# Layers 1 to 3 of a four-layer network on one core: a new order of the expert layer, constant products in TensorE's queue, and work of the second feed-forward layer on ScalarE

## The edit

In phase 1 the norm of the next group moves from experts 5 to 7 to experts 0, 1 and 4, its transposes and its gate one expert ahead, `qc` from experts 2 to 5 to experts 5, 6, 8 and 9, and in the first group the splitting of weights (`w`) two experts back. Two waits and one place in SyncE's queue of transfers change with it. `keep_going` puts 4 to 10 products of two constants, each 128 x 128 by 128 x 512 in bf16, into a bank that the stage opens and then overwrites, ahead of that stage's own waits. In phase 3 the squares (`kact`), the scaling of x by mu (into xk and xr, which get two buffers each), the norm of the output that the last group of phase 2 left, and the norm of the next group's x go to ScalarE; VectorE adds the shifted part and applies the norm's gain and offset; GpSimd's `diff` and, in phase 3, its `affine` stages go. The order of phase 3 is new.

```diff
-            if part == "first" and AHEAD + e < NE0:
-                order.append(("w", AHEAD + e))
+            if part == "first" and 2 <= e < 2 + NE0 - AHEAD:
+                order.append(("w", AHEAD + e - 2))
             order += hidden(e + 3)
-            if 2 <= e < 6:
-                order.append(("qc", e - 2))
-            if 5 <= e < 5 + len(dve):
-                order.append(dve[e - 5])
+            if e in (5, 6, 8, 9):
+                order.append(("qc", (5, 6, 8, 9).index(e)))
+            if e in (0, 1, 4):
+                order.append(dve[(0, 1, 4).index(e)])
+            if 10 <= e < 7 + len(dve):
+                order.append(dve[e - 7])
+            if e == 7:
+                order += pe[0:2]
             if e == 8:
-                order += pe[0:2]
-            if e == 9:
                 order += pe[2:]
-            if following == 1 and 10 <= e < 10 + GATES[1]:
-                order.append(("gate", e - 10))
+            if following == 1 and 9 <= e < 9 + GATES[1]:
+                order.append(("gate", e - 9))
             if following == 1 and e == 10 + GATES[1]:
                 order.append(("ct",))
...
     if phase == 3:
-        more = part != "last"
-        ln = [("ln", 0), ("ln", 1), ("ln", 2)]
+        ln = [("ln", k) for k in range(3)]
         tail = [("tail", k, 0) for k in range(8)]
-        affine = [("affine", k, half, 0) for k in range(4) for half in range(2)]
+        k, r, vv = ([(name, 0), (name, 1)] for name in ("k", "r", "vv"))
+        k += [("kact",)]
         if part == "first":
-            return (tail[0:2] + [("k", 0), ("k", 1)] + turned(3) + tail[2:3] + [("diff",)] + affine
-                    + [("r", 0), ("r", 1), ("kact",), ("mix",)] + ln + [("vv", 0), ("vv", 1)])
+            return (k + tail[0:2] + turned(3) + r + [("mix",)] + tail[2:3] + [("norm",)] + ln[0:2] + vv + ln[2:3] + tail[3:4])
         if part == "second":
-            return ([("k", 0), ("k", 1)] + turned(3) + [("diff",)] + tail[3:8] + [("r", 0), ("r", 1), ("kact",), ("mix",)]
-                    + [("vv", 0), ("vv", 1), ("oqt", 0), ("woq", 0, 0), ("woq", 1, 0)] + ln)
-        return ([("ln", 0), ("ln", 1)] * more + [("k", 0), ("k", 1)] + turned(3) * more + [("diff",)] * more
-                + [("r", 0), ("r", 1), ("kact",)] + [("ln", 2)] * more + [("mix",)] * more + [("vv", 0), ("vv", 1)])
+            return (k + tail[4:5] + turned(3) + tail[5:7] + r + [("mix",)] + tail[7:8] + [("oqt", 0)] + vv + [("woq", 0, 0), ("woq", 1, 0)] + ln)
+        if part == "loop":
+            return k + r + turned(3) + vv[0:1] + [("mix",)] + vv[1:2] + ln
+        return k + r + vv
...
-        xr = work_q[:, 0:KT * GT].rearrange("p (k n) -> p k n", k=KT)
-        xk = work_q[:, 1024:1024 + KT * GT].rearrange("p (k n) -> p k n", k=KT)
-        diff = work_v[:, 2048:2048 + KT * GT].rearrange("p (k n) -> p k n", k=KT)
+        xr, xk = ([w_attn[:, (2 + 2 * parity_ + j) * 1024:(3 + 2 * parity_ + j) * 1024].rearrange("p (k n) -> p k n", k=KT)
+                   for parity_ in range(2)] for j in range(2))
...
+        one_less = csm[:, 0:2, 0:KT]
+        shift, shift_t = csm[:, 2, :], csm[:, 3, :]
...
+        def side_of(st, n):
+            return ({"first": 0, "second": 1, "loop": 0, "last": 1}[st.part] + n) % 2
...
                 coefficients(0, st.a("ct") + 1)
                 spread_pair(0, 0)
                 spread_pair(0, 1)
+                sp.wait_ge(spread_in[0], 16)
+                sp.wait_ge(spread_in[1], 16)
...
                         spread_pair(i, two)
-                        if two == 4 and i + 1 < NG:
+                        if two == 7 and i + 1 < NG:
...
-                    elif stage == "diff":
-                        v = lambda z: z[:, :, :].rearrange("p k (b n) -> p (k b) n", b=GB)
-                        pool.wait_ge(a_done, st.a("xt", 1, 1) + 1)
-                        pool.tensor_tensor(v(diff)[:, :, 1:P], v(xnT)[:, :, 1:P], v(xnT)[:, :, 0:P - 1], ALU.subtract
-                                           ).then_inc(diff_ready, 1)
...
+            def keep_going(bank, times):
+                for _ in range(times):
+                    pe.matmul(bank[:, :], identb[:, :], causal[:, :, :], start=True, stop=True, skip_group_check=True)
...
                         kt, _ = at
                         bank = open_a(st, *key)
                         if kt == 0:
+                            if ph == 3 or (ph, st.part) == (2, "last"):
+                                keep_going(bank, 10)
                             pe.wait_ge(xn_ready, st.normalised())
...
-                        bank = open_a(st, *key)[:, :].bitcast(BF16).rearrange("p (k n) -> p k n", k=KT)
+                        whole = open_a(st, *key)
+                        keep_going(whole, 6)
...
                         b, n = at
                         bank = open_a(st, *key)
+                        keep_going(bank, 6)
                         if b == 0:
                             pe.wait_ge(a_done, st.a_drained("cqt", n))
                         product(bank[:, 0:D], [(xqT[:, kt, b * P:(b + 1) * P], wq1[:, kt, :]) for kt in range(KT)]
...
                         b, n = at
                         bank = open_d(st, *key)
+                        if st.part == "last":
+                            keep_going(bank, 4)
                         pe.wait_ge(a_done, st.a_drained("av", b, n))
                         for r in range(4):
...
                         b, n = at
                         bank = open_a(st, *key)
+                        keep_going(bank, 6)
                         pe.wait_ge(d_done, st.d_drained("kv", b, n))
                         pe.wait_ge(a_done, st.a_drained("q", b, n))
...
-                        bank = open_a(st, *key)[:, :].bitcast(BF16).rearrange("p (k n) -> p k n", k=KT)
+                        whole = open_a(st, *key)
+                        keep_going(whole, 10)
+                        bank = whole[:, :].bitcast(BF16).rearrange("p (k n) -> p k n", k=KT)
...
                         if f == 0:
+                            keep_going(bank, 10)
                             pe.wait_ge(mix_ready, st.i + 1)
...
+                        if half == 0:
+                            keep_going(bank, 10)
                         pe.wait_ge(kact_ready, st.i + 1)
...
+                    elif stage == "kact":
+                        act.wait_ge(a_done, st.a("k", 1) + 1)
+                        act.activation(kact[:, :, :], krelu[:, :, :], ACT.Square).then_inc(kact_ready, 1)
+                    elif stage == "mix":
+                        act.wait_ge(a_done, st.a("xt", 1, 1) + 1)
+                        for kt in range(KT):
+                            for j, z in ((1, xk), (0, xr)):
+                                ins = act.activation(z[side_of(st, 1)][:, kt, :], xnT[:, kt, :], ACT.Copy,
+                                                     scale=cols[:, j, kt:kt + 1])
+                            ins.then_inc(mix_scaled, 1)
+                    elif stage == "norm":
+                        act.wait_ge(tail_rstd, NG)
+                        for b in range(GB):
+                            ins = act.activation(o_norm[:, b, :], o_tok[:, b, :], ACT.Identity,
+                                                 scale=rstdt[:, b:b + 1], bias=shift_t[:, b:b + 1])
+                        ins.then_inc(tail_normed, 1)
+                    elif (stage, *at) == ("ln", 2) and ph == 3:
+                        act.wait_ge(shift_ready, st.i + 1)
+                        for b in range(GB):
+                            ins = act.activation(xn[:, b, :], x[:, st.normed, b, :], ACT.Identity,
+                                                 scale=rstd[:, b:b + 1], bias=shift[:, b:b + 1])
+                        ins.then_inc(xn_ready, 1)
...
-                            if ph in (3, 5, 7):
+                            if ph in (5, 7):
                                 dve.wait_ge(a_full, st.a("xt", 1, 1) + 1)
                             if ("ln", 1, *at[1:]) in st.seg.roots:
                                 refined(st, ("ln", 1, *at[1:]), rstd, nv[:, :], na_[:, :])
-                            for b in range(GB):
+                            if ph == 3:
+                                stt(shift, mv[:, :, 0], -1.0, rstd, ALU.mult, ALU.mult).then_inc(shift_ready, 1)
+                            for b in range(0 if ph == 3 else GB):
                                 ins = ts(xn[:, b, :], x[:, group, b, :], mv[:, b, 0:1], rstd[:, b:b + 1],
                                          ALU.subtract, ALU.mult)
                             if quantised(st):
                                 dve.drain()
-                            else:
+                            elif ph != 3:
...
+                            if ph == 3:
+                                stt(shift_t, mvt[:, :, 0], -1.0, rstdt, ALU.mult, ALU.mult)
                             dve.drain().then_inc(tail_rstd, 1)
                         elif k == 3:
```

(39 more changed lines are left out.)

## The program it belongs to

```python
# first feed-forward part: gate (softmax, best 4 of 16 within 2 of 4 groups), then
h1 = jnp.einsum('td,edi->tei', xt, w1)
h3 = jnp.einsum('td,edi->tei', xt, w3)
a = jax.nn.silu(h1) * h3
y = jnp.einsum('tei,eid,te->td', a, w2, c)
z = jax.nn.silu(xt @ ws1) * (xt @ ws3) @ ws2
...
# second attention: q, k, v = bit_linear(...); softmax; out
out = (out - mu) * jax.lax.rsqrt(var + LN_EPS) * ln_gamma + ln_beta
return bit_linear(out, wo)      # rms norm, rounding to 8 bits, product
...
# second feed-forward part
x_prev = jnp.concatenate([jnp.zeros((B, 1, C), x.dtype), x[:, :-1, :]], axis=1)
xr = mu_r * x + (1.0 - mu_r) * x_prev
xk = mu_k * x + (1.0 - mu_k) * x_prev
r = jax.nn.sigmoid(jnp.einsum('btc,dc->btd', xr, W_r))
k_act = jnp.square(jax.nn.relu(jnp.einsum('btc,dc->btd', xk, W_k)))
out = r * jnp.einsum('btc,dc->btd', k_act, W_v)
```

## The kernel as it stood

| what | value |
|---|---|
| device time, median of 3 runs | 1547.59 us (1544.02 to 1547.70) |
| profiled execution | 1551.23 us, span 1549.5 us |
| PE busy | 1337.2 us (86%), weight loads 1123.8 us |
| DVE busy | 935.4 us (60%) |
| ACT busy | 580.1 us (37%) |
| POOL busy | 478.5 us (31%) |
| mean granted TensorE clock | 0.913 of full speed |
| chain of waits | PE 36%, issue 32%, DVE 14%, POOL and its queue 10% |

### Its profile

How to read it: one execution, slowest core, us unless ns; L and a number is a source line. 1 busy time by engine, 2 the same in 40 slices (tenths; PEclk the granted TensorE clock), 3 DMA queues, 4 the chain that set the end, 5 groups by cost and what they waited for, 6 DMA issues and landing times.

```text
span 1549.5 us, 30602 instructions
## 1 busy us (share of the span) xinstructions
PE 1337.2 (86%) x11514; PEld 1123.8 (73%) x11538; DVE 935.4 (60%) x2077; ACT 580.1 (37%) x1043; POOL 478.5 (31%) x553
## 2 busy tenths in 40 slices
PE   5899999998769989899886776589998889987997
PEld 4677787877658878778665654368887677766997
DVE  5763828377485665567468765856565355543774
ACT  3261624326333232322254542125552265542222
POOL 0260524328362322323425542311110031110332
PEclk9899999999889999999877866899998999996998
DMA  5100000020310112111310000000000000000000
GB/s 197 55 2 1 15 0 14 1 89 1 123 65 27 48 55 69 54 47 63 113 60 2 1 1 1 0 1 16 27 14 1 0 15 15 14 1 1 14 14 28
DMA packets 20412, 48.88 MB, mean 32 GB/s; under 512 B 4760, under 2 KB 11680, under 8 KB 19040
## 3 DMA queue, kind: packets, MB, share of 16 engines
q1 hardware_dynamic: 20320, 47.64, 8.8%
HBM read 45.40 MB, written 2.23 MB: 31 GB/s over the span
## 4 chain that ended last, share of the span: by engine, by line
PE 36%; issue 32%; DVE 14%; POOLq 5%; POOL 5%; ACT 3%; DVEq 3%; DMA 1%; SPq 0%; ACTq 0%
PE s_pair L970 6%; PE d_bank L970 6%; PE a_bank L970 5%; PE t_pair L970 3%; PE t_pair L1249 2%; PE s_pair L1249 2%; PE s_pair L1089 2%; POOLq L928 2%; PE d_bank L1089 2%; DVE work_q L1880 1%; DVE xn L1704 1%; POOLq L828 1%; PE t_pair L1133 1%; DVE work_k L1889 1%; PE s_pair L1125 1%
## 5 line engine op out<-in xcount | busy, mean ns | idle before, releaser
L1779 DVE TENSOR_REDUCE cmxs<-s_pair 128x8 f32<-128x1024 f32 x96 | 117.2, 1220 | 66.9 <-PE s_pair L1125 65.6
L1133 PE MATMUL t_pair<-work_q,work_k 32*128 32x128 f32 x1536 | 154.6, 320 | 0.0
L1125 PE MATMUL s_pair<-work_k,work_q 32*128 32x256 f32 x768 | 118.7, 430 | 35.5 <-DVE cmxs L1779 18.6
L842 POOL TENSOR_TENSOR work_k_r<-work_k,work_k_r 128x512 fp32r<-128x512 f32 x56 | 74.3, 1327 | 187.7 <-ACT work_k_r L1516 187.7
L1133 PEld LDWEIGHTS t_pair<-work_q,work_k 32*128 32x128 f32 x1536 | 129.6, 207 | 2.3
L1125 PEld LDWEIGHTS s_pair<-work_k,work_q 32*128 32x128 f32 x768 | 76.9, 204 | 51.4 <-issue 36.4
L821 POOL TENSOR_TENSOR rstds<-nv,minus_half 128x4 f32<-128x4 f32 x31 | 33.2, 1069 | 256.8 <-DVE nv L1690 256.7
L871 POOL TENSOR_TENSOR prob<-prob,rden 128x512 f32<-128x512 f32 x64 | 66.5, 1039 | 97.3 <-DVE rden L1796 96.7
L1516 ACT ACTIVATE work_k_r<-work_k 128x512 fp32r<-128x512 f32 x56 | 35.4, 632 | 162.3 <-DVE work_k L1889 135.2
L1130 PE MATMUL t_pair<-c_hi 12*128 12x128 bf16 x768 | 89.8, 230 | 1.8 <-ACT c_hi L1440 1.6
L906 POOL TENSOR_TENSOR c_hi<-cmxs,ones 128x16 bf16<-128x16 f32 x48 | 10.8, 225 | 201.8 <-DVE cmxs L1779 201.5
(11 more groups left out here) (543 smaller groups left out, 4279.5 us busy)
## 6 DMA issues: line engine op xcount, KB each, us to landing
x_hi<-coef_rows SPq DMA_DIRECT2D x16, 512.0 KB, 3.8
c_hi<-coef_rows SPq DMA_DIRECT2D x16, 512.0 KB, 3.9
ctxT<-in_ctxT SPq DMA_DIRECT2D x12, 512.0 KB, 3.5
w_ffn<-in_w SPq DMA_DIRECT2D x3, 1024.0 KB, 9.2
w_ffn<-in_w SPq DMA_DIRECT2D x1, 2304.0 KB, 8.3
work_v<-in_ctx SPq DMA_DIRECT2D x4, 512.0 KB, 4.1
w_ffn<-in_we SPq DMA_DIRECT2D x1, 2048.0 KB
out<-x SPq DMA_DIRECT2D x4, 512.0 KB, 2.9
```

Source lines behind the costliest of these rows:

```text
L842: pool.tensor_tensor(act_lo[e % 4], act0[:, e % 2, :], act_hi[e % 4].bitcast(F32), ALU.subtract).then_inc(act_split, 1)
L1125: mm_s = pe.matmul(s_pair[:, e, f * 256:(f + 1) * 256].rearrange("p (e k) -> p e k", e=2), qT[strip(r), f, seq], kTm[strip(r), f, :, seq], ...
L1133: mm_t = pe.matmul(t_pair[:, e, m * P:(m + 1) * P], kTm[strip(r), f, m % 2, seq_t], qT[strip(r), f, seq_t], start=False, stop=True)
L1779: dve.tensor_reduce(cmxs[:, j // 2 % 2, 2 * (j % 2):2 * (j % 2) + 2, :], s_pair[:, :, :].rearrange("p e (m k) -> p e m k", m=4), AX.X, ALU.max
```

## Measured

The edit cost 0.77% of the run time.

The changed kernel takes 1558.58 us (median of 4 runs, 1556.63 to 1560.09) against 1547.4 us before (4 runs, 1544.02 to 1547.7): ratio 1.0077, 95% interval 1.0058 to 1.0095. It is slower by 0.8%, 52 us above the forecast of 1507 us and outside its range. The profiled execution took 1558.12 us, its span is 1556.4 us.

What follows compares the result with a forecast made beforehand. The prediction took TensorE, waiting for VectorE, to bound the expert layer, and VectorE to be busiest in the second feed-forward part. 1547.6 - 27 - 14, with constant products at 0, gave 1506.6, say 1507 us; range 1486 to 1530 us.

Steps and rivals of the forecast that it cites:

- forecast of 27 us: Expert layer: the new order shortens two TensorE waits for VectorE; with the clock the stall costs, 27 us less.
- The forecast's two terms: Expert layer: nearly all of the 21.8 us norm wait and a third to a half of the 20.4 us gate wait go.
- The wait for the norm: Expert layer: TensorE's 21.8 us wait for the next group's norm nearly all goes, with three experts of slack instead of one.
- The second term: Expert layer: the 20.4 us wait for the gate's coefficients falls by a third to a half, given one expert more.
- of some 18 us, and the shorter handoffs, I count 14 us: Second feed-forward part: VectorE gives up squares, first mix columns and 16 of 20 norm pieces; 14 us less.
- I set the two even: 0 us: Constant products, second attention: 55 us at full clock against 8 us idle time and a clock of 0.68; net 0 us.
- The way to a slower kernel that the forecast named: Second attention: constant products delay scores and maxima without lifting the clock, costing 55 us against 41 us gained; 1562 us.
- The 0.04 for a slower kernel: Whole kernel: the chance given to a slower result, beside 0.93 for faster and 0.03 for within 0.3%.

## Looking back

### Why the prediction was wrong

The forecast was 1507 us: 27 us less in the expert layer, 14 us less in the second feed-forward part, and constant products that pay for themselves. Measured were 1558.6 us, 0.8% slower. The main cause is the constant products that TensorE computes in its queue ahead of its waits: without any of them the changed kernel takes 1531.6 us, ratio 0.9874 to the kernel before, with them 1.0077, so they cost about 31 us (1.0077 / 0.9874 = 1.0206; ratios are used because the kernel before took 1547.4 us beside the one and 1552.1 us beside the other).

The expert layer. Its forecast of 27 us nearly came out, in part by luck: the new order alone, put into the kernel before, took 1521.4 against 1550.8 us, ratio 0.9807, 29 us less. But by the traces only 22.9 us of that lie in the layer (358.0 to 335.1 us), and 7.3 us come behind it, from stages that the order does not touch; no run shows why. The forecast's two terms add up to more than its 27 us even before the clock (21.8 us and 6.8 to 10.2 us), and what the layer gained is about the first of them alone. The wait for the norm held: it went from 21.8 us to nothing, and the hole at 440 us closed (8.1 to 18.5 of 20 us busy, granted clock 0.76 to 1.00). The second term was wrong: the wait for the gate's coefficients was to fall by a third to a half, and it went from 20.4 us to 24.2 us. The list starts the gate one expert ahead and leaves the stage that asks for its result where it was; yet in the last of the four waits VectorE took 27.0 us from the gate's first maximum to the coefficients, 26.0 us before, and TensorE waited 3.4 us, 3.6 us before. Why the expert won did not help was not tested.

The second feed-forward part. The step that failed is "of some 18 us, and the shorter handoffs, I count 14 us". VectorE did lose that work, 15 us of it (54.9 to 40.0 us busy), but the time did not fall with it: the changed kernel without constant products is 0.7%, about 10 us, above the one with the new expert order alone. The premise was that VectorE is the busiest engine there. Over the whole stretch of 78.9 us VectorE was busy for 54.9 us and TensorE for 57.2 us, and neither was full. The likely reading is that the stretch is a chain that passes from engine to engine, and that work moved to ScalarE stays in the chain; the new order of the part came with it, and no run has either alone. What VectorE no longer computes it waits for, 16.0 us for products instead of 3.6 us and 14.2 us for ScalarE's scaled x. The traces place 4.1 us there and differ by 3.1 us over the whole span; the rest of the 10 us is in no trace, since the profiled execution of the kernel without constant products was 6 us under its median.

The constant products. The step that failed is "I set the two even: 0 us". For the 240 products of the second attention's slots the terms were there: 55 us of products, some idle time, a clock of 0.68 to win back; they were not set against each other. The other 208, in the same attention's output, the second feed-forward part and two later attentions, were not priced at all: at 0.218 us each they are 45 us more. From the end of the expert layer to the first group of the second attention in x, 104.3 us before and 118.1 us after, the trace has 169 of them, 36.8 us by 0.218 us each (some matmul records are missing; the 184 weight loads would make it 40.1 us and raise the next term by as much). TensorE's other work went from 81.2 us to 66.6 us (103.4 - 36.8) as its clock rose from 0.75 to 0.97, which pays 14.6 us, and its idle time from 23.1 to 14.7 us, which pays 8.4 us. The rest, 13.8 us, is what the stretch grew by. The clock can pay no more than the part of the work that ran at half rate, and idle time only where the products stand before a wait that is longer than they are. At the 16 pairs of transposes of q and k TensorE had waited 1.1 us in total, and six products in a row took 1.31 us before one of them.

The way to a slower kernel that the forecast named, at 1562 us, comes within 3 us of the measured time by luck: there the clock was to stay down and all 55 us to be lost, against 41 us gained. In fact the clock rose, 31 us were lost, and the second feed-forward part lost about 10 us; the sum, 31 + 10 - 29 = 12 us, is the 11 us measured. The 0.04 for a slower kernel was too low with a term that was set to zero between a cost of 55 us and a gain never summed.

What smaller numbers of products could give is seen in one place. Three instead of six at the places of the second attention brought the clock of its first stretch to 0.92 and cost nothing measurable (ratio 0.9916, and 0.9918 with none there), but gained nothing either. Behind the second feed-forward part they may pay. From VectorE's last addition to x in the third attention to the kernel's end, the three kernels that keep the products at the output's transposes of the last groups (`to`) took 366.9 to 368.2 us in their traces, the five without them 372.1 to 376.2 us. But cut at the first addition of the third feed-forward part it is 353.2 to 354.7 against 354.9 to 360.4 us, and the 354.9 us are those of the kernel before with the new expert order alone, which has no constant products. So other things move this stretch by as much, and that the products pay there is not shown. No run has these products alone.

### What to carry to other kernels

Work added to raise an engine's clock is bought with that engine's time: add up its columns at full clock, and set against them only the idle time at the very places where it stands and the time that the real work ran at half rate; where that is not clearly more, expect it to cost. A product in front of a wait that is already over delays what stands behind it; try the smallest number first, since here three of six already brought the clock. Price every place, not only the one with the most products. And before work is moved off an engine, look whether that engine bounds the stretch: here two engines stood at about 70% with long waits between them, and 15 us taken from one of them gained nothing. Whether fewer or shorter links would have gained is not shown here.

### What the runs showed of the hardware

The granted clock rose with products whose results are never used: with 240 of them in the second attention the first stretch went from 0.75 to 0.97, with 120 to 0.92. Six matmuls of 512 columns in bf16 took 1.31 us at a granted clock of 1.00, 0.218 us each. The time of the unchanged kernel lay at 1547.4, 1552.1 and 1550.8 us in the three sets of runs, so differences under half a per cent between kernels of different sets are not sure; the 0.7% put down to the second feed-forward part is little more than that.
